# Prologue of a fused four-layer kernel reordered, its pooling weights spread by ScalarE, part of its biases built by VectorE

## The chip, the cores and the metric

One core of one Trainium2 chip. The metric is the device time of one execution in microseconds (us), the median of three runs.

## The reference, cut to what matters

x has 128 rows of 32 tokens with 128 features. Four layers run one after the other, each added to x.

```
# layer 0: attention pooling over prefix, postfix or all-but-one of a row's 32 tokens
scores = tanh(x @ W1 + b1) @ v
p = softmax(where(mask(type of row), scores, -1e30));  x = x + (p @ x) / cnt
# layer 1: 16 heads of 8 features, 32 x 32 scores; each row uses either a sparse list of keys
# or all keys with a prior bias, chosen by 10 * exp(-5 * u) >= 1
x = x + softmax(Q K^T * scale + bias(row)) V @ Wo.T + bo
# layer 2: FFN 128 -> 512 -> 128, weights + 2 * (common low rank) + 2 * (low rank of the row's expert)
x = x + relu(x @ Wi_eff.T) @ Wo_eff(expert of row).T
# layer 3: FFN 128 -> 512 (exact gelu) -> 96 shared features and 32 of the row's expert
x = x + concat(h @ fc2.T + b, h @ We[row].T + be[row])
```

## The kernel before

The 4,096 tokens are worked in 8 blocks of 512 tokens (4 tiles of 128, each 4 rows). The main loop is a software pipeline: step n runs layers 0 and 1 of block n (and the scorer and pooling of block n+1) between the two FFNs of the blocks before. Ahead of it stands a prologue without such a partner: it runs layers 0 and 1 of block 0 alone, and among them builds the tables and weights that all blocks use: the masks and token counts of layer 0, the counts and biases of layer 1, the products of the low-rank factors added to the FFN weights, the effective output weights of the eight experts, and a high and a low part of the FFN weights. The order on each engine is fixed by the program, and engines wait for each other by semaphores. In the prologue VectorE's order is: pooling weights of block 0, counts, x1, keys, bias, and then the attention of block 0 mixed with further preparation. TensorE fills some gaps with products whose result nobody reads (`keep_busy`).

Of the kernel before, what the change touches and what calls it, by code (L numbers as in the profile page):

```python
# [71 lines left out]
def cond_resid_kernel(nc, xt, xn, ints, bools, cols, attn_w, rank_w, ffn_w, fc2t, e3t, out):  # L72
    with ExitStack() as ctx:
# [66 lines left out]
        poolP = sb("poolP", [P, G, P])  # L140
        x1T = sb("x1T", [D, TOK])
# [24 lines left out]
        btmp = hT[:, 0:2, :].rearrange("p c (r s) -> p (c r) s", s=S)  # L166
# [7 lines left out]
        WOUT = [pB1, pA0, pB0, pB2]  # L174
# [9 lines left out]
        bias_sb = sem("bias_sb")  # L184
# [5 lines left out]
        l0_step, l0_exp, pool_ps, x1_sb = sem("l0_step"), sem("l0_exp"), sem("pool_ps"), sem("x1_sb")  # L190
# [43 lines left out]
        @block.sync  # L234
        def _(sp):
            def load_xT(i):
                at(sp, x1_sb, i)
                sp.dma_start(xT[:, :], xt[i]).then_inc(ld_xT, 16)

            def load_xN(i):  # L240
                at(sp, pool_ps, i)
                sp.dma_start(xN[:, :, :], xn[i]).then_inc(ld_xN, 16)

            def load_x(i):
                load_xT(i)
                load_xN(i)

            def store(i):
                at(sp, res_sb, i + 1)
                sp.dma_start(out[i], o_s[:, :, :]).then_inc(st_out, 16)  # L250

            sp.sem_inc(st_out, 16)
            load_xT(0)
            sp.dma_start(attn_s[:, 0:A_Q], attn_w[:, 0:A_Q]).then_inc(ld_w1, 16)
            load_xN(0)
            sp.dma_start(attn_s[:, A_Q:A_END], attn_w[:, A_Q:A_END]).then_inc(ld_attn, 16)
            sp.dma_start(rank_s[:, :], rank_w).then_inc(ld_rank, 16)
            for a, b in ((0, W_I), (W_I, W_END)):
                sp.dma_start(ffn_s[:, a:b], ffn_w[:, a:b]).then_inc(ld_ffn, 16)
            sp.dma_start(e3t_s[:, :, :, :], e3t).then_inc(ld_rw, 16)  # L260
            for c in range(FC):
                sp.dma_start(rw[:, :, c, 0:SHARED],
                             fc2t[:, c, :].unsqueeze(1).to_broadcast([P, ROWS, SHARED])).then_inc(ld_rw, 16)
            load_x(2)

            def gather(i):

                for r in DMA_ROWS:
                    if r % Q4 == 0:
                        at(sp, out_ps, G * (i - 1) + r // Q4 + 1)  # L270
                    e = sp.value_load(e2i[0:1, bass.ds(ROWS * i + r, 1)], min_val=0, max_val=E2 - 1)
                    sp.dma_start(rwo[:, r, :, :].rearrange("p c d -> p (c d)"),
                                 weff[:, bass.ds(e, 1), :, :].rearrange("p o c d -> p (o c d)")).then_inc(rwo_sb[r // Q4], 16)

            sp.wait_ge(ids_sb, IDS_END)
            sp.wait_ge(weff_sb, E2)
            sp.wait_ge(w_low, 3)
            gather(0)
            with sp.Fori(3, NBLK) as n:
                load_x(n)  # L280
                gather(n - 2)
                store(n - 3)
            gather(NBLK - 2)
            store(NBLK - 3)
            gather(NBLK - 1)
            store(NBLK - 2)
            store(NBLK - 1)
            sp.wait_ge(st_out, 16 * (NBLK + 1))
# [3 lines left out]
        def _(pool):  # L292
# [118 lines left out]
            subtract_max(0, 1)  # L411
            subtract_max(0, 2)
            subtract_max(0, 3)
            weight_lows(N_EIA, W_EIA, P + F, 1)
            weight_lows(N_I, W_I, F, 2)
            weight_lows(N_FC1, W_FC1, F, 3)

            of_sparse, of_dense, both = bias_steps(G, TILES)
            pool.wait_ge(prep, P_BIAS)
            pool.tensor_tensor(*of_sparse).then_inc(bias_sb, 1)  # L420
            pool.tensor_tensor(*of_dense).then_inc(bias_sb, 1)
            pool.wait_ge(bias_sb, 2)
            pool.tensor_tensor(*both).then_inc(bias_sb, 1)

            def step_of(n):

                at(pool, x3b_sb, n - 1)
                if isinstance(n, int) and n == 1:
                    pool.wait_ge(weff_sb, E2)
                out_weights(n - 1)  # L430
                if isinstance(n, int) and n == 1:
                    pool.wait_ge(bias_sb, 3)
                if isinstance(n, int) and n == 1:
                    pool.wait_ge(ld_rw, 16 * N_RW)
                subtract_max(n, 0)
                subtract_max(n, 1)
                expert_weights(n - 1, 0)
                subtract_max(n, 2)
                expert_weights(n - 1, 1)
                subtract_max(n, 3)  # L440
                expert_weights(n - 1, 2)
                expert_weights(n - 1, 3)
                biased_x3(n - 1)
# [11 lines left out]
        def _(act):  # L455
            act.dma_start(ints_s[:, :], ints).then_inc(ld_ints, 16)
            act.dma_start(cols_s[:, :], cols).then_inc(ld_cols, 16)
            for a, b in ((0, TH * A0), (TH * A0, P)):
                act.dma_start(scorer_s[a:b, :], cols[0:b - a, C_B1:C_V + 1]).then_inc(ld_scorer, 16)
# [9 lines left out]
            def l0_exps(i):  # L469
                at(act, l0_step, L0_STEPS * i + 3)  # L470
                act.activation(l0e[:, :, :], l0s[:, :, :], ACT.Exp).then_inc(l0_exp, 1)

# [31 lines left out]
            def out_factor():  # L504
                act.wait_ge(aT_ps, 1)
                act.activation(aT[:, :], pB0[:, :], ACT.Copy).then_inc(aT_sb, 1)

            def expert_out(half, j):
                act.wait_ge(weff_ps, Q4 * half + j + 1)
                act.activation(weff[:, 2 * j:2 * j + 2, 2 * half:2 * half + 2, :].rearrange("p k c d -> p c k d"),  # L510
                               WOUT[j][:, :].rearrange("p (c k d) -> p c k d", c=2, k=2),
# [30 lines left out]
            l0_exps(0)  # L542
            act.wait_ge(prep, P_COUNT)
# [8 lines left out]
            act.wait_ge(ld_ffn, 16 * N_FFN)  # L552
            exps(0, 0)
            out_factor()
            exps(0, 1)
            tanh(1)
            weight_highs(N_EIA, W_EIA, P + F)
            act.wait_ge(prep, P_PRODUCTS)
            weight_highs(N_I, W_I, F)
            exps(0, 2)  # L560
            weight_highs(N_FC1, W_FC1, F)
# [5 lines left out]
            l0_exps(1)  # L567
# [6 lines left out]
            def step_of(n, last, next_block=True):  # L574
# [17 lines left out]
                table(n, ACT.Gelu)  # L592
                out_rows(n - 1)
# [18 lines left out]
        def _(pe):  # L612
# [21 lines left out]
            def pooling(i):  # L634

                at(pe, ld_xN, 16 * (i + 1))
                at(pe, l0_step, L0_STEPS * (i + 1))
# [121 lines left out]
            def out_factor():  # L759

                pe.wait_ge(ld_ffn, 16 * N_FFN)
                pe.wait_ge(prep, P_PRODUCTS)
                for c in range(FC):
                    last = pe.transpose(pB0[:, P * c:P * c + P], ffn_s[:, W_EOA + P * c:W_EOA + P * c + P],
# [3 lines left out]
            def base_out(half, j):  # L768
# [5 lines left out]
                if half == 0 and j == 2:  # L774
                    pe.wait_ge(aT_sb, 1)
                if half == 0 and j == 3:
                    pe.wait_ge(prep, P_FBIAS)
                if half == 1:
# [3 lines left out]
                mm(WOUT[j][:, :], ident[:, :],  # L782
# [3 lines left out]
            def pairs_out(half):  # L786

                if half == 0:
                    pe.wait_ge(bpair_sb, 3)
                for c in range(2):  # L790
                    for j in range(Q4):
                        k = slice(S * j, S * j + S)
                        first = P * (2 * half + c)
                        last = mm(WOUT[j][:, 2 * P * c:2 * P * c + 2 * P], aT[k, first:first + P],
# [58 lines left out]
            keep_busy(8, pS0, x2p[0])  # L853
# [3 lines left out]
            keep_busy(1, pS0, x2p[0])  # L857
            pe.wait_ge(vblk_sb, 1 + Q4)
            scorer_out(0)
            keep_busy(6, pS0, x2p[0])  # L860
            pooling(0)
            pe.wait_ge(ld_attn, 16)
# [5 lines left out]
            prepare_wi()  # L868
            prepare_wo()
            keep_busy(2, pS0, x2p[0])  # L870
            scores(0, 0)
            prepare_last_bias()
            keep_busy(3, pA0, x2p[0])
            base_out(0, 0)
            base_out(0, 1)
            scores(0, 1)
# [3 lines left out]
            base_out(0, 2)  # L880
            pe.wait_ge(th_sb, 2)
            weigh(0, 0)
            scorer_out(1)
            base_out(0, 3)
# [6 lines left out]
            base_out(1, 3)  # L891
            weigh(0, 3)
            pairs_out(1)
            attn_out(0)
            pe.wait_ge(w_high, 1)
            keep_busy(2, pS0, ffn_p[0])
            pe.wait_ge(weff_sb, Q4 + 2)
            pooling(1)

            def step_of(n, last, next_block=True):  # L900
# [14 lines left out]
                else:  # L915
                    pe.wait_ge(w_low, 2)
# [29 lines left out]
                if last is None:  # L946
                    pe.wait_ge(w_low, 3)
# [25 lines left out]
        def _(dve):  # L973
# [8 lines left out]
            def prepare_pooling():  # L982
# [7 lines left out]
                mask_tokens(0, G)  # L990
# [14 lines left out]
            def prepare_counts():  # L1005
# [3 lines left out]
                        cols_s[:, C_IOTA:C_IOTA + S].unsqueeze(2).to_broadcast([P, S, S]), ALU.is_equal))  # L1009
                step(dve.tensor_reduce(ntab[:, :], hits[:, :, :], AX.X, ALU.add))  # L1010
# [5 lines left out]
            def prepare_bias():  # L1016
# [6 lines left out]
                assert PREP_VEC[0] == P_BIAS  # L1023
# [16 lines left out]
            def pool_weights(i, part):  # L1040
# [21 lines left out]
                for q in range(Q4):  # L1062
                    k = slice(S * q, S * q + S)
                    dve.transpose(poolP[k, :, k], l0e[k, :, :]).then_inc(l0_step, 1)
# [87 lines left out]
            pool_weights(0, 1)  # L1152
            prepare_counts()
            x1(0)
# [5 lines left out]
            prepare_product(W_O, pB1, 2)  # L1160
            assert PREP_VEC[0] == P_WO
            prepare_product(W_I, pB0, 1)
            assert PREP_VEC[0] == P_PRODUCTS
            turn(0, 0)
            prepare_biases()
            score_max(0, 2)
            turn(0, 1)
            score_max(0, 3)
            mask_tokens(G, TILES)
            count_tokens(G, TILES)  # L1170
            turn(0, 2)
            normalise(0, 0)
            pool_weights(1, 0)
            turn(0, 3)
            normalise(0, 1)
            pool_weights(1, 1)
# [4 lines left out]
            def step_of(n, last, next_block=True):  # L1181
# [8 lines left out]
                if last is None:  # L1190
                    dve.wait_ge(bias_sb, 3)
# [10 lines left out]
                if next_block:  # L1202
                    pool_weights(n + 1, 1)
                turn(n, 3)
# [23 lines left out]
P_BIAS = 15  # L1228
# [3 lines left out]
L0_STEPS = 11  # L1232
# [81 lines left out]
```

## Time and profile before

| what | value |
|---|---|
| time, median of 3 runs | 287.2 us (284.54 to 287.98) |
| the profiled execution, its own time | 288.02 us |
| its span | 286.1 us |
| TensorE busy | 257.0 us (90%), mean granted clock 0.957 |
| VectorE busy | 198.6 us (69%) |
| ScalarE busy | 129.8 us (45%) |
| GpSimd busy | 126.0 us (44%) |
| keys of a block on VectorE, L1073 (kb, 128x2048) | 2,346 ns each |
| x2 of block 0 starts on VectorE (L1111) | at 53.46 us |
| the load of expert weights for block 0 is first issued | at 57.39 us |

Busy tenths in 40 slices of the span (7.15 us each):

```
PE   6569898578999999999999999999999999879985
DVE  3763487797787878787878787878787878272030
PEclk9857579999999999999999999999999999999999
```

The first seven or so slices are the prologue; from then on TensorE is busy in nearly every slice until the end. PE is TensorE, DVE VectorE, ACT ScalarE, POOL GpSimd; PEclk is the clock granted to TensorE in tenths of full speed.

### The profile page before, as it was taken

The numbers are of one execution on the slowest core, as the hardware profiler recorded it, in microseconds if no ns is written. First come the engines' busy times: TensorE is split into PE (matmuls) and PEld (weight loads), VectorE is DVE, ScalarE is ACT, GpSimd is POOL, SyncE is SP. The second block draws the span as 40 slices with busy tenths as digits, with TensorE's granted clock in tenths as the row PEclk, the third lists the DMA queues.
The fourth block names the chain that finished last, engine by engine and source line by source line (L and its number), as shares of the span: only waits on it lengthen the run. The fifth ranks groups of instructions, "written<-read, shape, count | busy, mean of one in ns | idle before, by whom it ended". The sixth has DMA issues, their size and how long they took to land.

```text
span 286.1 us, 12527 instructions
## 1 busy us (share of the span) xinstructions
PE 257.0 (90%) x4825; PEld 186.6 (65%) x4825; DVE 198.6 (69%) x352; ACT 129.8 (45%) x225; POOL 126.0 (44%) x245
## 2 busy tenths in 40 slices
PE   6569898578999999999999999999999999879985
PEld 3336344356858775778577857785778677748854
DVE  3763487797787878787878787878787878272030
ACT  3215054228453844475447534753565348432240
POOL 1783259506450655064506550655064416461420
PEclk9857579999999999999999999999999999999999
DMA  7969000066125521552055216520643551255001
GB/s 219 369 184 272 0 2 3 24 234 223 43 80 195 209 79 46 212 215 76 36 221 205 88 27 229 191 102 9 245 186 147 221 188 39 76 216 193 2 0 39
DMA packets 26893, 38.25 MB, mean 134 GB/s; under 512 B 10721, under 2 KB 10977, under 8 KB 26738
## 3 DMA queue, kind: packets, MB, share of 16 engines
q1 hardware_dynamic: 25986, 36.98, 35.8%
q10 hardware_dynamic: 880, 0.89, 1.2%
q8 instruction: 19, 0.31, 0.5%
q14 instruction: 8, 0.07, 0.1%
HBM read 10.60 MB, written 2.10 MB: 44 GB/s over the span
## 4 chain that ended last, share of the span: by engine, by line
PE 68%; DVE 21%; ACT 5%; issue 3%; DMA 1%; ACTq 1%; POOL 1%; DVEq 0%; POOLq 0%
PE pB L828 10%; PE pB L749 10%; PE pB L703 7%; PE pB L707 6%; PE pS L678 6%; PE pA L646 6%; PE pB L704 5%; PE pV L693 3%; PE pV L658 3%; DVE x_l L1139 2%; DVE oT L1107 2%; DVE x_l L1115 2%; ACT hT L493 2%; DVE on L1101 2%; DMA scorer_s<-cols_dram 1%
## 5 line engine op out<-in xcount | busy, mean ns | idle before, releaser
L363 POOL TENSOR_TENSOR sc<-sc,rmax 128x512 f32<-128x512 f32 x32 | 34.4, 1076 | 68.3 <-DVE rmax L1086 68.3
L382 POOL COPY rw<-e3t_s 128x128 f32 x128 | 38.1, 297 | 51.4 <-issue 45.0
L489 ACT ACTIVATE ex<-sc 128x512 f32<-128x512 f32 x32 | 20.2, 630 | 32.7 <-POOL sc L363 32.5
L1081 DVE SCALAR_TENSOR_TENSOR sc<-pS,bias 128x512 f32<-128x512 f32 x32 | 21.7, 678 | 18.6 <-PE pS L678 18.6
L828 PE MATMUL pB<-rw,hT 128*32 128x128 f32 x1024 | 31.8, 274 | 1.0 <-ACT hT L497 1.0
L749 PE MATMUL pB<-rwo,hT 128*32 128x128 f32 x1024 | 30.0, 273 | 2.3 <-ACT hT L493 2.1
L749 PEld LDWEIGHTS pB<-rwo,hT 128*32 128x32 f32 x1024 | 27.7, 110 | 3.6 <-issue 2.2
L828 PEld LDWEIGHTS pB<-rw,hT 128*32 128x32 f32 x1024 | 27.2, 110 | 3.4 <-issue 2.7
L1092 DVE STREAM_TRANSPOSE pt<-ex 128x512 f32<-128x512 f32 x32 | 22.7, 709 | 8.0 <-ACT ex L489 7.7
L392 POOL COPY rwo<-weff 128x512 f32 x32 | 21.3, 670 | 11.2 <-issue 6.1
L493 ACT ACTIVATE hT<-pB 128x512 f32<-128x512 f32 x32 | 18.3, 596 | 16.4 <-PE pB L707 16.2
L1086 DVE TENSOR_REDUCE rmax<-sc 128x16 f32<-128x512 f32 x32 | 22.0, 687 | 1.1
L693 PEld LDWEIGHTS pV<-vb,pt 128*32 128x32 f32 x1024 | 12.6, 111 | 13.8 <-issue 10.2
L516 ACT ACTIVATE x_h<-x2T 128x512 fp32r<-128x512 f32 x8 | 5.1, 632 | 35.3 <-DVE x2T L1111 35.3
L678 PE MATMUL pS<-kb,qT 32*32 32x128 f32 x1024 | 19.6, 284 | 1.6 <-DVE sc L1081 1.2
L1073 DVE SCALAR_TENSOR_TENSOR kb<-pA,bqk,cols_s 128x2048 f32<-128x2048 f32 x8 | 18.8, 2346 | 2.3 <-PE pA L646 2.3
L482 ACT ACTIVATE vb<-pV 32x512 f32<-32x512 f32 x32 | 20.0, 626 | 0.6
L646 PE MATMUL pA<-x1T,attn_s 128*128 128x512 f32 x32 | 16.9, 655 | 3.4 <-DVE x1T L1069 3.4
L678 PEld LDWEIGHTS pS<-kb,qT 32*32 32x32 f32 x1024 | 15.0, 107 | 7.2 <-issue 7.2
L703 PE MATMUL pB<-x_h,ffn_h 128*128 128x512 f32 x40 | 18.8, 471 | 0.2 <-ACT x_h L516 0.2
L707 PE MATMUL pB<-x_l,ffn_h 128*128 128x512 f32 x40 | 16.6, 415 | 1.6 <-DVE x_l L1115 1.6
L693 PE MATMUL pV<-vb,pt 128*32 128x36 f32 x1024 | 15.4, 200 | 2.4 <-ACT vb L482 1.0
(162 smaller groups left out, 507.2 us busy)
## 6 DMA issues: line engine op xcount, KB each, us to landing
rwo<-weff SPq DMA_DIRECT2D x96, 256.0 KB, 2.3
rw<-fc2t_dram SPq DMA_DIRECT2D x4, 768.0 KB, 12.2
out_dram<-o_s SPq DMA_DIRECT2D x8, 256.0 KB, 2.3
xT<-xt_dram SPq DMA_DIRECT2D x7, 256.0 KB, 2.6
xN<-xn_dram SPq DMA_DIRECT2D x7, 256.0 KB, 2.9
e3t_s<-e3t_dram SPq DMA_DIRECT2D x1, 1024.0 KB, 11.1
rwo<-ffn_w_dram SPq DMA_DIRECT2D x1, 896.0 KB, 6.9
rwo<-ffn_w_dram SPq DMA_DIRECT2D x1, 512.0 KB, 12.2
```

What stands on the lines that cost most here:

```text
L363: pool.tensor_tensor(sc[:, g % 2, :, :], sc[:, g % 2, :, :], rmax[:, g % 2, :].unsqueeze(2).to_broadcast([P, H, S]), ALU.subtract).then_in ...
L382: pool.tensor_copy(rw[:, r, :, SHARED:D], e3t_s[:, bass.ds(e, 1), :, :].rearrange("p o c n -> p (o c) n"))\
L493: act.activation(hid[:, c, :], [pB1, pB2, pB0, pB1][c][:, :], ACT.Relu).then_inc(hid_sb, 1)
L646: mm(ps[:, :], w[:, :], x1T[:, :], start=True, stop=True).then_inc(done, 1)
L678: last[u] = mm(by_head(pS[u])[S * q:S * q + S, :, g, :], qT[k, row], kb[k, :, row], start=True, stop=True)
L693: last = mm(pV[S * h4:S * h4 + S, at_col:at_col + w], pt[:, hg % 2, G * h4 + g, :], vb[:, g, H4 * hg + h4, :, :], start=True, stop=True)
L703: mm(ps, w[0], x[0], start=start, stop=False)
L707: return mm(ps, w[0], x[1], start=False, stop=stop)
L749: last = mm(pB2[S * q:S * q + S, P * g:P * g + P], hid[:, c, tok], rwo[:, Q4 * g + q, c, :], start=(c == 0), stop=(c == FC - 1))
L828: last = mm(pB2[S * q:S * q + S, P * g:P * g + P], hT[:, c, tok], rw[:, Q4 * g + q, c, :], start=(c == 0), stop=(c == FC - 1))
L1086: dve.tensor_reduce(rmax[:, g % 2, :], sc[:, g % 2, :, :], AX.X, ALU.max).then_inc(mx_sb, 1)
L1092: dve.transpose(pt[:, g % 2, :, :], ex[:, g % 2, :, :]).then_inc(pt_sb, 1)
```

## The change

Program order is changed on every engine in the prologue, and three things are done in another way:

- VectorE runs x1 of block 0 ahead of the counts (only the comparison `hits` stays ahead of it), masks all tiles at the start, and builds the later biases in two parts, which GpSimd built before in one.
- The pooling weights are transposed by one VectorE instruction into a new tile `poolT`, and four ScalarE copies spread them to the diagonal blocks of `poolP`; before, four VectorE transposes wrote these blocks. This holds for every block, in the loop too.
- TensorE runs the second pair of scores ahead of the base products of the expert output weights (products with the identity), pools block 1 ahead of the last weighing of block 0, and has more `keep_busy` products. Two small loads move from ScalarE's queue to SyncE's. `btmp` gets a tile of its own.

```diff
+        poolT = sb("poolT", [P, G, S])
-        btmp = hT[:, 0:2, :].rearrange("p c (r s) -> p (c r) s", s=S)
+        btmp = sb("btmp", [P, TILES, S])
-        WOUT = [pB1, pA0, pB0, pB2]
+        WOUT = [[pB1, pA0, pB0, pB2], [pB1, pS0, pB0, pB2]]
 # SyncE
             sp.dma_start(attn_s[:, 0:A_Q], attn_w[:, 0:A_Q]).then_inc(ld_w1, 16)
+            for a, b in ((0, TH * A0), (TH * A0, P)):
+                sp.dma_start(scorer_s[a:b, :], cols[0:b - a, C_B1:C_V + 1]).then_inc(ld_scorer, 16)
             load_xN(0)
 # GpSimd
             subtract_max(0, 1)
+            weight_lows(N_EIA, W_EIA, P + F, 1)
             subtract_max(0, 2)
+            weight_lows(N_FC1, W_FC1, F, 2)
             subtract_max(0, 3)
-            weight_lows(N_EIA, W_EIA, P + F, 1)
-            weight_lows(N_I, W_I, F, 2)
-            weight_lows(N_FC1, W_FC1, F, 3)
-
-            of_sparse, of_dense, both = bias_steps(G, TILES)
-            pool.wait_ge(prep, P_BIAS)
-            pool.tensor_tensor(*of_sparse).then_inc(bias_sb, 1)
-            pool.tensor_tensor(*of_dense).then_inc(bias_sb, 1)
-            pool.wait_ge(bias_sb, 2)
-            pool.tensor_tensor(*both).then_inc(bias_sb, 1)
+            weight_lows(N_I, W_I, F, 3)
 # ScalarE
-            for a, b in ((0, TH * A0), (TH * A0, P)):
-                act.dma_start(scorer_s[a:b, :], cols[0:b - a, C_B1:C_V + 1]).then_inc(ld_scorer, 16)
+            def spread_weights(i):
+                at(act, l0_step, L0_STEPS * (i + 1))
+                at(act, pool_ps, i)
+                for q in range(Q4):
+                    k = slice(S * q, S * q + S)
+                    act.activation(poolP[k, :, k], poolT[k, :, :], ACT.Copy).then_inc(spread_sb, 1)
...
             l0_exps(0)
+            act.wait_ge(busy_sb, 2)
+            spread_weights(0)
...
             act.wait_ge(ld_ffn, 16 * N_FFN)
+            weight_highs(N_EIA, W_EIA, P + F)
             exps(0, 0)
+            weight_highs(N_FC1, W_FC1, F)
+            exps(0, 1)
             out_factor()
-            exps(0, 1)
             tanh(1)
-            weight_highs(N_EIA, W_EIA, P + F)
-            act.wait_ge(prep, P_PRODUCTS)
-            weight_highs(N_I, W_I, F)
             exps(0, 2)
-            weight_highs(N_FC1, W_FC1, F)
+            l0_exps(1)
             expert_out(0, 0)
             expert_out(0, 1)
             exps(0, 3)
             expert_out(0, 2)
             expert_out(0, 3)
-            l0_exps(1)
+            spread_weights(1)
+            act.wait_ge(prep, P_PRODUCTS)
+            weight_highs(N_I, W_I, F)
             expert_out(1, 0)
...
                 table(n, ACT.Gelu)
+                if next_block:
+                    spread_weights(n + 1)
                 out_rows(n - 1)
 # TensorE
             def pooling(i):
                 at(pe, ld_xN, 16 * (i + 1))
-                at(pe, l0_step, L0_STEPS * (i + 1))
+                at(pe, spread_sb, Q4 * (i + 1))
...
-            keep_busy(8, pS0, x2p[0])
+            keep_busy(9, pS0, x2p[0])
             pe.wait_ge(ld_w1, 16)
             pe.sem_inc(fin_ps, 1)
             scorer_in(0)
-            keep_busy(1, pS0, x2p[0])
+            keep_busy(2, pS0, x2p[0])
             pe.wait_ge(vblk_sb, 1 + Q4)
             scorer_out(0)
-            keep_busy(6, pS0, x2p[0])
+            keep_busy(14, pS0, x2p[0])
             pooling(0)
+            keep_busy(2, pS0, x2p[0])
             pe.wait_ge(ld_attn, 16)
             keys(0)
             queries(0)
             values(0)
             pe.wait_ge(ld_rank, 16)
             pe.wait_ge(ld_cols, 16)
-            prepare_wi()
             prepare_wo()
             keep_busy(2, pS0, x2p[0])
             scores(0, 0)
+            prepare_wi()
             prepare_last_bias()
-            keep_busy(3, pA0, x2p[0])
+            keep_busy(4, pA0, x2p[0])
+            scores(0, 1)
             base_out(0, 0)
-            base_out(0, 1)
-            scores(0, 1)
             out_factor()
             pe.wait_ge(v_sb, Q4)
             scorer_in(1)
-            base_out(0, 2)
+            base_out(0, 1)
             pe.wait_ge(th_sb, 2)
             weigh(0, 0)
+            pe.wait_ge(aT_sb, 1)
             scorer_out(1)
+            base_out(0, 2)
             base_out(0, 3)
             pairs_out(0)
...
+            pairs_out(1)
+            pe.wait_ge(weff_sb, 2)
+            pooling(1)
             weigh(0, 3)
-            pairs_out(1)
+            pe.wait_ge(w_high, 1)
+            keep_busy(5, pA1, ffn_p[0])
             attn_out(0)
-            pe.wait_ge(w_high, 1)
-            keep_busy(2, pS0, ffn_p[0])
-            pe.wait_ge(weff_sb, Q4 + 2)
-            pooling(1)
+            keep_busy(4, pA1, ffn_p[0])
 # VectorE
-                mask_tokens(0, G)
+                mask_tokens(0, TILES)
                 count_tokens(0, G)
...
-                for q in range(Q4):
-                    k = slice(S * q, S * q + S)
-                    dve.transpose(poolP[k, :, k], l0e[k, :, :]).then_inc(l0_step, 1)
+                at(dve, spread_sb, Q4 * i)
+                dve.transpose(poolT[:, :, :], l0e[:, :, :]).then_inc(l0_step, 1)
...
             pool_weights(0, 0)
             pool_weights(0, 1)
+            prepare_hits()
+            x1(0)
             prepare_counts()
-            x1(0)
             dve.wait_ge(bqk_sb, HG)
             keys(0)
             prepare_bias()
             score_max(0, 0)
             score_max(0, 1)
-            prepare_product(W_O, pB1, 2)
+            prepare_product(W_O, pB1, 1)
-            prepare_product(W_I, pB0, 1)
+            turn(0, 0)
+            score_max(0, 2)
+            prepare_product(W_I, pB0, 3)
-            turn(0, 0)
             prepare_biases()
-            score_max(0, 2)
             turn(0, 1)
             score_max(0, 3)
-            mask_tokens(G, TILES)
             count_tokens(G, TILES)
+            pool_weights(1, 0)
             turn(0, 2)
             normalise(0, 0)
-            pool_weights(1, 0)
+            pool_weights(1, 1)
             turn(0, 3)
+            later_bias(G, 2 * G)
             normalise(0, 1)
-            pool_weights(1, 1)
             x2(0)
             x1(1)
...
                     pool_weights(n + 1, 1)
+                if last is None:
+                    later_bias(2 * G, TILES)
                 turn(n, 3)
```

## Rows read from the trace of the kernel before

**Rows 1.** Timeline, 11 to 17 us: start, length, engine, line, instruction [idle before <-releaser]

```profile
11.77 1.23 DVE L1008 TENSOR_TENSOR bias<-idxm,cols_s 128x1024 f32<-128x1024 f32 x1
11.88 1.73 PE L640 MATMUL pA<-poolP,xN 128*128 128x128 f32 x8 [2.53 <-DVE poolP L1064]
...
16.15 0.69 DVE L1069 TENSOR_TENSOR x1T<-pA,xT 128x512 f32<-128x512 f32 x1
```

**Rows 2.** Timeline, 25 to 37 us: the two pairs of scores of block 0

```profile
25.24 1.51 PE L678 MATMUL pS<-kb,qT 32*32 32x128 f32 x64
...
33.92 1.96 PE L678 MATMUL pS<-kb,qT 32*32 32x128 f32 x64
...
36.03 0.69 DVE L1081 SCALAR_TENSOR_TENSOR sc<-pS,bias 128x512 f32<-128x512 f32 x1 [4.03 <-PE pS L678]
```

**Rows 3.** Busy time by stretch: busy us (instructions), granted TensorE clock, DMA share, GB/s

```profile
core 0: us, PE busy (x) PEld busy (x) DVE busy (x) ACT busy (x) POOL busy (x), PEclk, DMA share, GB/s
...
12.00:16.00 4.00, 1.61 (x8) 1.32 (x8) 3.86 (x5) 0.23 (x1) 3.75 (x5) 0.53 0.86 265
...
32.00:36.00 4.00, 4.00 (x68) 2.03 (x67) 0.00 (x0) 0.00 (x0) 0.00 (x0) 0.50 0.00 0
```

More of the change, by code:

```diff
@@ L183, in cond_resid_kernel @@
         w_high, w_low = sem("w_high"), sem("w_low")
-        bias_sb = sem("bias_sb")
         prep_act, prep_pe, prep_pool = sem("prep_act"), sem("prep_pe"), sem("prep_pool")
@@ L189, in cond_resid_kernel @@
         h_ps, th_sb, s_ps = sem("h_ps"), sem("th_sb"), sem("s_ps")
-        l0_step, l0_exp, pool_ps, x1_sb = sem("l0_step"), sem("l0_exp"), sem("pool_ps"), sem("x1_sb")
+        l0_step, l0_exp, spread_sb, pool_ps, x1_sb = (
+            sem("l0_step"), sem("l0_exp"), sem("spread_sb"), sem("pool_ps"), sem("x1_sb"))
         q_ps, k_ps, v_ps = sem("q_ps"), sem("k_ps"), sem("v_ps")
@@ L429, in step_of @@
                     pool.wait_ge(weff_sb, E2)
+                    pool.wait_ge(w_low, 3)
                 out_weights(n - 1)
-                if isinstance(n, int) and n == 1:
-                    pool.wait_ge(bias_sb, 3)
                 if isinstance(n, int) and n == 1:
@@ L505, in out_factor @@
                 act.wait_ge(aT_ps, 1)
-                act.activation(aT[:, :], pB0[:, :], ACT.Copy).then_inc(aT_sb, 1)
+                act.activation(aT[:, :], pA1[:, :], ACT.Copy).then_inc(aT_sb, 1)
             def expert_out(half, j):
@@ L510, in expert_out @@
                 act.activation(weff[:, 2 * j:2 * j + 2, 2 * half:2 * half + 2, :].rearrange("p k c d -> p c k d"),
-                               WOUT[j][:, :].rearrange("p (c k d) -> p c k d", c=2, k=2),
+                               WOUT[half][j][:, :].rearrange("p (c k d) -> p c k d", c=2, k=2),
                                ACT.Copy).then_inc(weff_sb, 1)
@@ L761, in out_factor @@
                 pe.wait_ge(ld_ffn, 16 * N_FFN)
-                pe.wait_ge(prep, P_PRODUCTS)
+                pe.wait_ge(q_sb, 1)
                 for c in range(FC):
-                    last = pe.transpose(pB0[:, P * c:P * c + P], ffn_s[:, W_EOA + P * c:W_EOA + P * c + P],
+                    last = pe.transpose(pA1[:, P * c:P * c + P], ffn_s[:, W_EOA + P * c:W_EOA + P * c + P],
                                         ident[:, :])
@@ L774, in base_out @@
                 if half == 0 and j == 2:
-                    pe.wait_ge(aT_sb, 1)
+                    pe.wait_ge(prep, P_PRODUCTS)
                 if half == 0 and j == 3:
                     pe.wait_ge(prep, P_FBIAS)
-                if half == 1:
+                if half == 1 and j == 1:
+                    pe.wait_ge(sc_sb, 3)
+                elif half == 1:
                     pe.wait_ge(weff_sb, j + 1)
@@ L781, in base_out @@
                 base = ffn_s[:, W_O + P * first:W_O + P * first + 2 * P]
-                mm(WOUT[j][:, :], ident[:, :],
+                mm(WOUT[half][j][:, :], ident[:, :],
                    base.rearrange("p (c d) -> p c d", c=2).unsqueeze(2).to_broadcast([P, 2, 2, D]),
@@ L793, in pairs_out @@
                         first = P * (2 * half + c)
-                        last = mm(WOUT[j][:, 2 * P * c:2 * P * c + 2 * P], aT[k, first:first + P],
+                        last = mm(WOUT[half][j][:, 2 * P * c:2 * P * c + 2 * P], aT[k, first:first + P],
                                   bpair[k, :, :], start=False, stop=(c == 1))
@@ L879, in _ @@
             scorer_in(1)
-            base_out(0, 2)
+            base_out(0, 1)
             pe.wait_ge(th_sb, 2)
             weigh(0, 0)
+            pe.wait_ge(aT_sb, 1)
             scorer_out(1)
+            base_out(0, 2)
             base_out(0, 3)
@@ L915, in step_of @@
                 else:
-                    pe.wait_ge(w_low, 2)
+                    pe.wait_ge(w_low, 3)
                     hidden(n - 1, 0)
@@ L945, in step_of @@
                 attn_out(n)
-                if last is None:
-                    pe.wait_ge(w_low, 3)
                 fc1(n - 1)
@@ L1003, in count_tokens, with prepare_hits @@
                 step(ts(c, c, -1.0, float(S), ALU.mult, ALU.add))
-            def prepare_counts():
+            def prepare_hits():
                 dve.wait_ge(ids_sb, IDS_IDX)
@@ L1009, in prepare_counts @@
                         cols_s[:, C_IOTA:C_IOTA + S].unsqueeze(2).to_broadcast([P, S, S]), ALU.is_equal))
+            def prepare_counts():
                 step(dve.tensor_reduce(ntab[:, :], hits[:, :, :], AX.X, ALU.add))
@@ L1022, in prepare_bias, with later_bias @@
                     step(tt(*args))
-                assert PREP_VEC[0] == P_BIAS
+            def later_bias(first, last):
+                for args in bias_steps(first, last):
+                    step(tt(*args))
             def prepare_product(first, ps, n):
@@ L1189, in step_of @@
                     pool_weights(n + 1, 0)
-                if last is None:
-                    dve.wait_ge(bias_sb, 3)
                 score_max(n, 0)
@@ L1227 @@
 P_COUNT = 9
-P_BIAS = 15
 P_WO = 16
@@ L1231 @@
 P_FBIAS = 19
-L0_STEPS = 11
+L0_STEPS = 8
 def kernel(**inputs):
```

## The prediction

> The change acts in the prologue, about the first 57 us, where no engine is full: a chain passes between VectorE and TensorE, and whatever shortens it brings the loop forward whole. From there TensorE is busy in nearly every slice, and its work is unchanged.
>
> First gain. Pooling of block 0 ends at 13.6 us, yet x1 waits until 16.15 behind the counts on VectorE [rows 1]. Now only the comparison of 1.23 us stands ahead of x1. One transpose and four ScalarE copies should take about as long as four transposes, so pooling starts near 12 us and x1 near 13.3. The counts then delay the keys: 0.7 for x1, about 3 for the rest of the counts and 2.35 for the keys give 19.3 us for the first scores, instead of 25.24 [rows 2]. Projections at the lower clock (0.53 in this stretch [rows 3]) hurt less, since VectorE now bounds. Gain about 6 us.
>
> Second gain. The second pair of scores stands behind two base products on TensorE at half clock, and VectorE idles 4.03 us for it [rows 2], with VectorE, ScalarE and GpSimd all at 0.00 busy in 32 to 36 us [rows 3]. Scores first removes these 4 us. The base products must still be done, later, but VectorE has work then. Masks early and one transpose take 2 us off VectorE's later chain; the biases of block 1 add 1.
>
> Sum: 6 + 4 + 1 = 11 us, less about 1 for the later biases in step 1 and for new waits: 10. In the loop the spread adds a hop from VectorE over ScalarE to TensorE, but pooling stands behind the expert products there and should have slack.
>
> The strongest way to the other side: the copies sit ahead of ScalarE's other work in each step and make TensorE wait, 1.5 us in seven steps, which returns the 10 us: 287.5 us.
>
> I expect 276.8 us, with 272.5 to 281.5 as the range; faster by over 2% 0.86, within 2% 0.12, slower by over 2% 0.02.

## The result, and the profile after

x1 and x2 are x behind layers 0 and 1. A score row is the VectorE instruction that adds the bias to one quarter of a block's scores; the third is the first that needs the second pair of scores. A weighing is the product of V with the softmax weights of one quarter, which VectorE turns (transposes) for it.

| | before | after |
|---|---|---|
| time, median | 287.59 us (284.54 to 288.57, 4 runs) | 279.57 us (278.25 to 279.83, 4 runs) |
| ratio | | 0.9728, 95% interval 0.9678 to 0.9777 |
| time of the profiled execution, its span | 288.02, 286.1 us | 279.37, 277.4 us |
| mean granted clock | 0.957 | 0.988 |
| x1 of block 0 starts | 16.15 us | 13.25 us |
| first scores start | 25.24 us | 18.84 us |
| third score row of VectorE starts | 36.03 us | 25.41 us |
| x2 of block 0 starts | 53.46 us | 44.53 us |
| x2 of block 7 starts | 254.1 us | 245.4 us |

The kernel is faster, by 8.0 us of median time and 8.7 us of span. The gain is complete when x2 of block 0 starts (53.46 - 44.53 = 8.93 us); from there to x2 of block 7 both kernels take 200.6 and 200.9 us. Executions of one kernel differ by some us with the stretches in which the low clock is granted, so where a trace below is not near its kernel's median the text gives both.

Lines of the timeline after, 10 to 16 us, which answer to [rows 1]:

```profile
10.17 0.31 DVE L1079 STREAM_TRANSPOSE poolT<-l0e 128x128 f32<-128x128 f32 x1
...
10.40 1.18 DVE L1017 TENSOR_TENSOR bias<-idxm,cols_s 128x1024 f32<-128x1024 f32 x1
10.57 1.30 ACT L471 ACTIVATE poolP<-poolT 32x128 f32<-32x128 f32 x4 [1.55 <-DVE poolT L1079]
...
12.02 1.13 PE L645 MATMUL pA<-poolP,xN 128*128 128x128 f32 x8 [1.17 <-ACT poolP L471]
...
13.25 0.69 DVE L1084 TENSOR_TENSOR x1T<-pA,xT 128x512 f32<-128x512 f32 x1 [1.67 <-PE pA L645]
...
15.11 0.18 DVE L1023 TENSOR_SCALAR ctab<-ntab 128x32 f32<-128x32 f32 x1
...
15.85 2.35 DVE L1088 SCALAR_TENSOR_TENSOR kb<-pA,bqk,cols_s 128x2048 f32<-128x2048 f32 x1
```

The copies to the diagonal take 1.30 us, pooling starts no earlier than before, but at full clock it takes 1.13 instead of 1.73 us, and x1 now waits for it and for nothing else. The keys start as soon as the counts are done.

Timeline after, 18 to 45 us, which answers to [rows 2] and shows what follows:

```profile
18.84 1.15 PE L683 MATMUL pS<-kb,qT 32*32 32x128 f32 x64
...
23.23 1.96 PE L683 MATMUL pS<-kb,qT 32*32 32x128 f32 x64
...
25.12 2.08 PE L789 MATMUL pB<-rwo,cols_s 128*128 128x512 f32 x2
...
25.41 0.65 DVE L1096 SCALAR_TENSOR_TENSOR sc<-pS,bias 128x512 f32<-128x512 f32 x1
...
36.57 0.67 DVE L1107 STREAM_TRANSPOSE pt<-ex 128x512 f32<-128x512 f32 x1
...
41.07 0.47 PE L698 MATMUL pV<-vb,pt 128*32 128x36 f32 x32
...
41.68 0.36 DVE L1113 RECIPROCAL rc<-pV 128x32 f32<-128x32 f32 x1 [3.62 <-PE pV L698]
...
44.53 0.75 DVE L1126 SCALAR_TENSOR_TENSOR x2T<-pV,bo_eff,x1T 128x512 f32<-128x512 f32 x1 [1.22 <-PE pV L704]
```

The third score row has no wait for scores any more; that wait was 4.03 us [rows 2]. A new one stands later: the last weights are turned at 37.24 us (36.57 + 0.67), but TensorE weighs with them only at 41.07, behind base products, pair products and the pooling of block 1, and VectorE is idle for 3.62 us.

Busy time by stretch after (columns as in [rows 3]). The first line answers to the stretch of 12 to 16 us, which was granted 0.53; the stretch without any work on three engines is gone:

```profile
12.00:16.00 4.00, 3.50 (x16) 2.16 (x17) 2.61 (x6) 1.40 (x2) 3.59 (x7) 1.00 0.96 301
...
23.00:30.00 7.00, 7.00 (x82) 3.60 (x80) 5.49 (x11) 3.15 (x6) 5.80 (x5) 0.52 0.85 234
30.00:44.00 14.00, 13.27 (x191) 7.34 (x190) 7.49 (x22) 6.81 (x15) 2.92 (x3) 1.00 0.01 2
```

TensorE is now busy all the time from 23 to 30 us, at a granted clock of 0.52, and for 13.27 of the next 14 us.

In the loop two things can be told from the traces. The later biases stand ahead of the last turn of step 1:

```profile
63.80 0.92 DVE L1039 TENSOR_TENSOR bias<-ltab,sparse 128x768 f32<-128x768 f32 x1
...
64.75 0.96 DVE L1039 TENSOR_TENSOR btmp<-ntab,dense 128x768 f32<-128x768 f32 x1
65.27 1.29 ACT L471 ACTIVATE poolP<-poolT 32x128 f32<-32x128 f32 x4
65.74 0.96 DVE L1039 TENSOR_TENSOR bias<-bias,btmp 128x768 f32<-128x768 f32 x1
66.73 0.71 DVE L1107 STREAM_TRANSPOSE pt<-ex 128x512 f32<-128x512 f32 x1
67.15 0.60 ACT L502 ACTIVATE lowm<-pB 128x512 f32<-128x512 f32 x1 [0.59 <-PE pB L754]
68.04 0.36 DVE L1113 RECIPROCAL rc<-pV 128x32 f32<-128x32 f32 x1 [0.60 <-PE pV L698]
```

The same ScalarE row (lowm, L502) started at 76.72 us before, 9.57 us later than now; the reciprocal at 77.01, only 8.97 us later. The 2.9 us of biases held the last turn back: its input was ready when ScalarE's exponentials ended at 63.85 us, and it started at 66.73. At the end of the step nothing of this is left: x2 of block 1 starts at 72.08 instead of 81.05 us, 8.97 earlier, against 8.93 for x2 of block 0. The four ScalarE copies (65.27) end before the row that ScalarE waits for is there.

### The profile page after: what moved, and what is told of

Same layout as the page of the kernel before. It is cut to its first block, busy times and chain, and to the rows that moved or that the text cites. A ratio compares the mean times of both kernels' runs of the same rounds, so it can differ in the third digit from the quotient of the medians.

```text
span 277.4 us, 12601 instructions
## 1 busy us (share of the span) xinstructions
PE 256.0 (92%) x4845; PEld 187.0 (67%) x4845; DVE 191.3 (69%) x333; ACT 139.5 (50%) x257; POOL 121.5 (44%) x242
## 4 chain that ended last, share of the span: by engine, by line
PE 38%; issue 19%; POOL 13%; POOLq 10%; DVE 9%; ACT 7%; DMA 1%; SPq 0%; ACTq 0%; DVEq 0%
POOLq L384 6%; PE pB L836 5%; PE pB L754 4%; POOL sc L366 4%; PE pB L708 3%; PE pB L712 3%; POOLq L394 3%; PE pS L683 3%; PE pB L789 2%; PE pB L709 2%; PE pA L645 2%; PE pA L651 2%; ACT L521 2%; POOL rw L385 2%; POOL x3b L374 2%
## 5 line engine op out<-in xcount | busy, mean ns | idle before, releaser
L385 POOL COPY rw<-e3t_s 128x128 f32 x128 | 39.4, 310 | 51.8 <-issue 45.6
L366 POOL TENSOR_TENSOR sc<-sc,rmax 128x512 f32<-128x512 f32 x32 | 33.5, 1049 | 57.5 <-DVE rmax L1101 57.4
L1113 DVE RECIPROCAL rc<-pV 128x32 f32<-128x32 f32 x16 | 5.5, 341 | 18.2 <-PE pV L698 18.2
```

The lines of the kernel that those rows point to most:

```text
L366: pool.tensor_tensor(sc[:, g % 2, :, :], sc[:, g % 2, :, :], rmax[:, g % 2, :].unsqueeze(2).to_broadcast([P, H, S]), ALU.subtract).then_in ...
L385: pool.tensor_copy(rw[:, r, :, SHARED:D], e3t_s[:, bass.ds(e, 1), :, :].rearrange("p o c n -> p (o c) n"))\
```

## The experiments

### Only the unread products added to the kernel before

```diff
-            keep_busy(8, pS0, x2p[0])
+            keep_busy(9, pS0, x2p[0])
...
-            keep_busy(1, pS0, x2p[0])
+            keep_busy(2, pS0, x2p[0])
...
-            keep_busy(6, pS0, x2p[0])
+            keep_busy(14, pS0, x2p[0])
             pooling(0)
+            keep_busy(2, pS0, x2p[0])
```

> The kernel before, with nothing but the unread products of the changed kernel in its first part: 9, 2 and 14 instead of 8, 1 and 6, and 2 more behind the pooling of block 0. If the clock carries the first gain (in the kernel before it is granted 0.5 from 12.4 to 22.4 us, and TensorE runs without a gap from 16.98 us to the first scores at 25.24), projections, values and low-rank products fall from about 8 us to 4.5 and the first scores start near 22 us, x2 of block 0 about 3.4 us earlier than 53.46, the time about 284. If the order alone carries it, the first scores stay within 0.7 us of 25.24, since x1 still stands behind the counts at about 16 us, and the time stays 287.

Measured: 287.43 us (282.94 to 290.18, 4 runs) beside 285.52 (283.52 to 289.24) of the kernel before on the same chip. The medians show no gain, but the four executions spread over 7.2 us, more than the 3 us that were in question, so the times alone decide nothing. The trace (of an execution of 287.49 us) has these lines:

```profile
14.66 2.10 DVE L1012 TENSOR_SCALAR ctab<-ntab 128x32 f32<-128x32 f32 x1
14.71 2.02 POOL L353 MEMSET vb<- 128x2304 f32 x1
...
17.31 0.69 DVE L1070 TENSOR_TENSOR x1T<-pA,xT 128x512 f32<-128x512 f32 x1
...
18.15 2.90 PE L646 MATMUL pA<-x1T,attn_s 128*128 128x512 f32 x3 [4.99 <-DVE x1T L1070]
...
25.78 1.50 PEld L678 LDWEIGHTS pS<-kb,qT 32*32 32x32 f32 x64 [0.65 <-issue]
```

Pooling did run at full clock, but TensorE then sat idle for 4.99 us waiting for x1, the granted clock was 0.51 in the stretch from 18 to 20 us, and the first scores came at 25.78 us, within the 0.7 us of 25.24 that were expected if the order alone carries the gain. The test is not a clean one: in this execution x1 started at 17.31 us, 1.16 later than in the kernel before, since the comparison waited for GpSimd and ctab took 2.10 instead of 1.31 us. From x1 to the first scores it took 8.47 us instead of 9.09. What the trace does show is that with x1 behind the counts these fillers leave a gap of 4.99 us and do not keep the clock up behind it.

### Old unread products in the changed kernel

The reverse edit in the changed kernel: 8, 1, 6 and none.

> The changed kernel with the unread products of the kernel before in its first part: 8, 1, 6 and none behind the pooling. If the clock matters, it falls to 0.5 from 12 to about 22 us, the first scores move from 18.84 to about 22.2 us and the time goes up by about 3 us to 282.5. If the order alone carries the first gain, the scores stay within 0.7 us of 18.84, the keys of VectorE being the last to come (18.2 us), and the time stays at 279.6.

Measured: 278.69 us (278.09 to 283.30, 5 runs), ratio to before 0.9719 (0.9617 to 0.9822), the same as the whole change. Its trace is of the execution of 283.30 us:

```profile
12.00:20.00 8.00, 7.05 (x22) 4.60 (x23) 5.77 (x10) 3.11 (x4) 7.04 (x14) 0.57 0.81 262
20.00:23.00 3.00, 3.00 (x77) 2.31 (x76) 0.25 (x2) 2.88 (x6) 2.31 (x6) 0.98 0.84 234
```

There the clock was 0.57 from 12 to 20 us and the first scores started at 21.65 us, 2.81 later than in the changed kernel, near the 22.2 us that were expected if the clock matters. But the median did not rise: three of the five executions took 278.09 to 278.69 us at a mean clock of 0.981 to 0.988, the other two 282.84 and 283.30 us at 0.970. So the new order without the added fillers can have the whole measured gain, and it does so where the clock is as high as in the changed kernel. Whether the fillers make the low clock rarer (none of the four executions of the changed kernel took more than 279.83 us) so few executions do not show.

### x1 of block 0 behind the counts again

```diff
             prepare_hits()
-            x1(0)
             prepare_counts()
+            x1(0)
```

> The changed kernel with x1 of block 0 put back behind the counts, all else left. As the prediction had it, the order gave most of the first gain: x1 would start near 16 us, the first scores near 22 us or later, and the time go up by 3 us or more. If the clock gave most, the counts take only about 2 us with the comparison already done, x1 starts near 14.5 instead of 13.25 us, and at full clock the first scores come near 20.5 instead of 18.84 us: 1 to 2 us more time.

Measured: 281.78 us (278.05 to 282.03, 4 runs), ratio 0.9799 (0.9693 to 0.9905); the profiled execution took 281.63 us with a span of 279.7, 2.3 more than the changed kernel's.

```profile
12.16 2.02 POOL L356 MEMSET vb<- 128x2304 f32 x1
12.90 1.32 DVE L1023 TENSOR_SCALAR ctab<-ntab 128x32 f32<-128x32 f32 x1
...
14.77 0.69 DVE L1084 TENSOR_TENSOR x1T<-pA,xT 128x512 f32<-128x512 f32 x1
...
20.35 1.15 PE L683 MATMUL pS<-kb,qT 32*32 32x128 f32 x64
```

x1 starts 1.52 us later (14.77 for 13.25), the first scores 1.51 later (20.35 for 18.84), x2 of block 0 2.15 later (46.68 for 44.53). So x1 ahead of the counts is worth 1.5 us up to the first scores and about 2 us in all, as much as was expected if the clock gave most of the first gain, and less than if the order had given it. The times alone say this weakly: one of the four executions took 278.05 us, and the interval of the ratio overlaps that of the changed kernel (0.9678 to 0.9777).

### Second pair of scores behind two base products again

```diff
-            scores(0, 1)
             base_out(0, 0)
+            base_out(0, 1)
+            scores(0, 1)
             out_factor()
             pe.wait_ge(v_sb, Q4)
             scorer_in(1)
-            base_out(0, 1)
```

> The changed kernel with the second pair of scores put back behind the first two base products, all else left. If VectorE bounds what follows, as the prediction's 4 us had it, the third score row of VectorE moves from 25.41 to about 29.5 us and x2 of block 0 from 44.53 to about 48.5, the time to 283.5. If TensorE bounds what follows (its products run without a gap from 22 to 34 us, the same number in both orders), the row moves by 4 us too, but x2 by less than 2, the time to 280 to 281.5.

Measured: 281.5 us (281.46 to 281.71, 4 runs), ratio 0.9827 (0.9748 to 0.9907); span 279.8.

```profile
26.64 1.15 PE L683 MATMUL pS<-kb,qT 32*32 32x128 f32 x64
27.84 0.69 DVE L1096 SCALAR_TENSOR_TENSOR sc<-pS,bias 128x512 f32<-128x512 f32 x1 [2.30 <-PE pS L683]
...
46.89 0.75 DVE L1126 SCALAR_TENSOR_TENSOR x2T<-pV,bo_eff,x1T 128x512 f32<-128x512 f32 x1 [1.22 <-PE pV L704]
```

The wait of VectorE for scores comes back with 2.30 us, the third row moves by 2.43 (27.84 for 25.41) and x2 of block 0 by 2.36 us. The step is worth some 2.4 us in the changed kernel. Both expectations had the size of the row's shift wrong (4 us): in this run the clock was back at 1.00 from 26 us on, and the second base product was shorter for it. The time of 281.5 us is what was expected if TensorE bounds what follows, but nearly the whole shift of the row arrives at x2, which speaks against TensorE as the only bound.

### Pooling weights spread by VectorE again

```diff
-                at(dve, spread_sb, Q4 * i)
-                dve.transpose(poolT[:, :, :], l0e[:, :, :]).then_inc(l0_step, 1)
+                for q in range(Q4):
+                    k = slice(S * q, S * q + S)
+                    dve.transpose(poolP[k, :, k], l0e[k, :, :]).then_inc(l0_step, 1)
# and no spread_weights on ScalarE; pooling waits for VectorE
```

> The changed kernel with the pooling weights written to the diagonal by four VectorE transposes again, no ScalarE copies and no tile between, in the prologue and in the loop; all else left. If the copies cost time in the loop (a hop from VectorE over ScalarE to TensorE in every step, 1.3 us of ScalarE each), the time falls by 1 us or more, towards 278 or below. If they earn something (VectorE has 1.0 us less in every block), it rises by 1 us or more. If neither binds, pooling of block 0 starts near 11.5 instead of 12.0 us, the first scores move by less than 0.7 us from 18.84, steps 1 to 7 keep their length within 0.1 us each, and the time stays between 279 and 280.2.

Measured: 279.66 us (278.46 to 280.25, 6 runs), ratio 0.9712 (0.9666 to 0.9757), against 0.9728 for the whole change: no difference. Its traced execution took 278.46 us.

```profile
10.22 1.30 DVE L1075 STREAM_TRANSPOSE poolP<-l0e 32x128 f32<-32x128 f32 x4
11.55 1.22 DVE L1012 TENSOR_TENSOR bias<-idxm,cols_s 128x1024 f32<-128x1024 f32 x1
11.67 1.13 PE L640 MATMUL pA<-poolP,xN 128*128 128x128 f32 x8 [0.77 <-DVE poolP L1075]
...
12.91 0.69 DVE L1080 TENSOR_TENSOR x1T<-pA,xT 128x512 f32<-128x512 f32 x1
```

Pooling starts at 11.67 instead of 12.02 us, x1 at 12.91 instead of 13.25, and x2 of block 0 at 43.50; from there to x2 of block 7 it takes 201.2 us (200.9 with the copies). In this trace x2 of block 0 comes 1.03 us earlier than in the changed kernel's, of which the copies explain the 0.34 us at x1; the medians do not differ. The spread neither earns nor costs time that can be measured.

### Three more unread products where TensorE waits for the expert ids

```diff
             prepare_wi()
+            keep_busy(3, pA0, x2p[0])
             prepare_last_bias()
```

> The changed kernel with three more unread products between the product for the first FFN weights and the one that waits for GpSimd's expert ids, where TensorE sits idle for 0.65 us at 21 us; all else left. If the low clock from 23.2 to 30.0 us (granted 0.50) is what took back part of the second gain, and the gap is what lowers it, the clock stays at 1.0, the second scores take 1.15 instead of 1.96 us and the base product 1.1 instead of 2.08, x2 of block 0 starts 2 to 3 us before 44.53 and the time falls to about 277. If the clock falls for another reason the trace shows 0.50 again from about 23 us and the time stays at 279.6 within 0.7. If the clock stays up and x2 does not move by more than 0.7 us, VectorE bounds this stretch and the clock took nothing back.

Measured: 277.46 us (276.84 to 281.26, 6 runs), ratio 0.9616 (0.9559 to 0.9672); the traced execution took 277.92 us, span 275.9.

```profile
23.00:30.00 7.00, 7.00 (x121) 3.53 (x119) 5.44 (x11) 3.16 (x6) 5.87 (x6) 1.00 0.84 229
...
25.55 0.65 DVE L1097 SCALAR_TENSOR_TENSOR sc<-pS,bias 128x512 f32<-128x512 f32 x1
...
40.14 0.36 DVE L1114 RECIPROCAL rc<-pV 128x32 f32<-128x32 f32 x1 [3.80 <-PE pV L698]
...
42.98 0.75 DVE L1127 SCALAR_TENSOR_TENSOR x2T<-pV,bo_eff,x1T 128x512 f32<-128x512 f32 x1 [1.22 <-PE pV L704]
```

The clock stays at 1.00 from 23 to 30 us where it was 0.52, the second scores take 1.15 instead of 1.96 us, and x2 of block 0 starts at 42.98, 1.55 us earlier. So the low clock in this stretch took back some 1.5 us of the change's gain; the expected 2 to 3 us was too much. x2 moved by more than 0.7 us, so VectorE alone does not bound this stretch. It waits for the last weighing at full clock too, 3.80 us. Four of the six executions took 276.84 to 277.92 us at a mean clock of 0.998 to 1.00, the other two 281.15 and 281.26 us at 0.982: the products do not keep the clock up every time.

That the idle time of 0.65 us is what lowers the clock is not shown. In the trace with the pooling weights spread by VectorE, TensorE was idle for only 0.04 us between 14 and 32 us, and the clock fell all the same (same columns):

```profile
20.00:22.00 2.00, 1.96 (x7) 1.01 (x6) 1.93 (x4) 1.43 (x3) 1.61 (x5) 0.89 1.12 306
22.00:24.00 2.00, 2.00 (x51) 1.35 (x56) 1.26 (x3) 0.92 (x2) 2.00 (x2) 0.50 0.61 158
```

What the three products show is that more work on TensorE at this place can keep the clock at 1.00, and what that is worth; why the clock falls there stays open.

## Why the prediction was right in the main, and the terms that it got wrong

x1 and x2 are x behind layers 0 and 1, and x2 of block 0 ends the prologue. The forecast was a gain of 10 us, to 276.8 us (its own sum, 287.2 less 10, gives 277.2) with a range of 272.5 to 281.5, out of three terms: 6 us up to the first scores, 4 us from the second scores ahead of the base products, 1 us from a shorter chain on VectorE, less 1 for biases in step 1. Measured were 279.57 us, 8.0 us less than before, ratio 0.9728 (0.9678 to 0.9777).

**The main cause of the gain is the new order of the prologue**: x1 ahead of the counts and the second scores ahead of the base products. With the added fillers of the first stretch (unread products that fill gaps of TensorE) taken out, the changed kernel still took 278.69 us, ratio 0.9719 (0.9617 to 0.9822), with two of five executions near 283; with only these fillers added to the kernel before it took 287.43 us (282.94 to 290.18), no gain that can be seen in this spread. Put back one at a time in the changed kernel, x1 behind the counts moved x2 of block 0 from 44.53 to 46.68 us (time 281.78, though one of four executions took 278.05), and the second scores behind two base products moved it to 46.89 us (time 281.5). Added up that is 4.5 of the 8.93 us by which x2 of block 0 came earlier; the two were not put back together. The rest was not isolated part by part: it goes with moves that the same traces show, a comparison that starts at 10.40 instead of 11.77 us, the product for the first FFN weights (1.08 us in the kernel before) behind the first scores instead of ahead of them, and TensorE's clock.

**About half of the gain comes with the clock, by an estimate.** Over the first 44 us the mean granted clock was 0.73 before and 0.92 after. Executions at nearly the same mean clock of the whole kernel tell the parts apart: the kernel before took 283.52 and 285.15 us at 0.982, the changed kernel 279.78 and 279.83 us at 0.981 and 0.980. So some 4 to 5 us are there at equal clock, an estimate from four executions that were not run side by side, and the others come with the higher clock. The new order can have that clock without the added fillers (0.981 to 0.988 in three of five executions); which of its parts brings it was not isolated.

**First term, 6 us until the first scores: right in size, incomplete in mechanism.** They moved from 25.24 to 18.84 us, 6.4 us. The prediction had pooling "near 12 us" (12.02), x1 near 13.3 (13.25) and the scores at 19.3. It took VectorE as the new bound and said that the low clock would hurt less. With the old fillers back in the changed kernel the clock was 0.57 from 12 to 20 us in the traced execution and the scores came at 21.65 us: the low clock costs 2.8 us there, so this step failed as well. Of the 6.4 us, 2.9 lie before x1 starts; the other 3.5 lie between x1 and the scores (9.09 us before, 5.59 after), where TensorE's projections ran at a granted clock of 0.5 before and at 1.00 after. That the order brings part of this clock is likely but not isolated: x1 follows pooling directly, so that TensorE has less of a gap. In the kernel before with added fillers it still had one of 4.99 us, and the clock was 0.51 behind it. The Trainium skill's page "TensorE: Matmul & The Clock Gate", in Part 1 on the clock gate, calls throttled the default state, which activity releases; that trace agrees.

**Second term, 4 us from scores first: right for the row that it spoke of.** The third score row of VectorE, the first to need the second pair of scores, moved by 10.62 us (36.03 to 25.41), 4.2 more than the first scores, against a wait of 4.03 us in the kernel before. Undone alone in the changed kernel the order is worth 2.4 us; in that trace the clock was back at 1.00 from 26 us on, so that the second base product ran for the most part at full clock.

**Third term, 1 us from a shorter VectorE chain: wrong, this is the step that failed most.** The stretch from the third score row to x2 of block 0 did not get 1 us shorter but 1.7 us longer: 17.43 us before (36.03 to 53.46), 19.12 after (25.41 to 44.53). The prediction said that the base products "must still be done, later, but VectorE has work then". It added up VectorE's instructions and left TensorE out. In the changed kernel TensorE is busy without a gap from 23 to 30 us at a clock of 0.52. With three more unread products at 21 us the clock stayed at 1.00 in the traced execution, the stretch took 17.43 us (25.55 to 42.98) and the time was 277.46 us (ratio 0.9616, 0.9559 to 0.9672): that is 1.7 of the 2.7 us between forecast and measurement of this term. For the rest the traces point to TensorE's order, which was not undone by itself: the last weights were ready at 37.24 us, and the weighing with them started at 41.07, behind base products, pair products and the pooling of block 1, while VectorE sat idle for 3.62 us (3.80 at full clock). The pooling there is not all loss, since x1 of block 1 starts right behind x2, 9.47 us earlier than before.

**The 1 us for biases in step 1 and new waits: the delay is there, the cost is not.** ScalarE's row of expert outputs in step 1 came 9.57 us earlier than before, the reciprocal behind the last turn of the softmax weights only 8.97, with 2.9 us of bias instructions ahead of that turn. But x2 of block 1 came 8.97 us earlier too, against 8.93 for x2 of block 0, so the step as a whole lost nothing.

**The way to the other side, copies that make TensorE wait in every step, did not happen.** From x2 of block 0 to x2 of block 7 it took 200.6 us before, 200.9 after, and 201.2 with the weights written to the diagonal by VectorE again; that kernel took 279.66 us. In step 1 the four copies (65.27 us, 1.29 us long) are over before the row at 67.15 that ScalarE has to wait for.

In sum: 6.4 + 4.2 - 1.7 = 8.9 us at x2 of block 0, and 8.7 us at the end. That this is so near the forecast of 10 is in part luck: the third term missed by 2.7 us, and 0.4 and 0.2 us more in the first two and 1 us that step 1 did not cost gave 1.6 of it back.

## What to carry to other kernels

Work that is moved from in front of one engine's critical product does not vanish; ask which engine has to do it later and at which clock, and price the later stretch by that engine too, not only by the one that waited before. Read the clock of each dense stretch too, for a stretch without a gap can run at half clock, as the one from 23 to 30 us did here: three unread products ahead of it gained 1.55 us at x2 in the trace, though two of six executions had a mean clock of only 0.982 again, and took 281.2 us. Where two consumers wait for one engine's result, put the one whose output feeds TensorE first, as x1 here against a table that only ScalarE and the biases need.

## What the runs showed of the hardware that was not expected

A small VectorE instruction can take as long as a GpSimd instruction that runs beside it. The maximum with 1 of 128x32 elements (ctab) took 0.18 us in the changed kernel, where it ran alone behind GpSimd's fill of vb. In the kernel before it took 1.31 us, to 15.59, beside a fill that ended at 15.56; with added fillers 2.10 us, from 14.66 to 16.76, beside a fill from 14.71 to 16.73; with x1 behind the counts 1.32 us, from 12.90 to 14.22, beside a fill from 12.16 to 14.18. In all three it ended 0.03 to 0.04 us after the fill. A reduction of 128x1024 elements that ran beside the same fill in the kernel before took 1.22 us, and 1.22 us where it ran ahead of the fill, so not every instruction is held. So of the 1.5 us that x1 ahead of the counts brings, about 1.1 is this wait, which the counts now meet too late to suffer. In the kernel before, a product of 128x4 elements (l0r) took 1.64 us beside a GpSimd addition that ended at 51.53 us, 0.02 us before it, and 0.16 us in the changed kernel, where that addition is gone. The Trainium skill's page "GPSIMD Engine Reference", section 1 (Specifications), says that GpSimd shares its memory interfaces with VectorE and contends with instructions in a two-port mode or with two inputs in SBUF; the trace agrees for the product, which has two inputs in SBUF. In which mode ctab ran, which has one input, no run here shows. In both cases the price was the whole rest of the GpSimd instruction.
